# Token-mixing products of a vision tower split into 64x64 quarters, with TensorE's middle stage written out

### What does this kernel compute?

```python
def _toeplitz_mix(v, pos, zero, neg):          # v: (b, h, n, d), d = 64, h = 8 heads
    a = jnp.concatenate([zero, pos[:, :n - 1], jnp.zeros((h, 1), v.dtype), neg[:, :n - 1][:, ::-1]], axis=-1)
    af = jnp.fft.rfft(a, n=m, axis=-1)
    vf = jnp.fft.rfft(v, n=m, axis=-2)
    y = jnp.fft.irfft(af[None, :, :, None] * vf, n=m, axis=-2)
    return y[:, :, :n, :]
...
u = jax.nn.silu(jnp.einsum('nbe,fe->nbf', x, u_w) + u_b)
v = jax.nn.silu(jnp.einsum('nbe,fe->nbf', x, v_w) + v_b)
y = _toeplitz_mix(vh, pos, zero, neg)
out = u * y
return jnp.einsum('nbf,ef->nbe', out, o_w) + o_b + query
```

### What was edited?

A 128x64 product with 128 moving columns, half of them multiplied with zeros, becomes two 64x64 products with 64 columns, one for each image: rows of the array by image, columns by head. All results of image 0 of an item go to one PSUM bank and those of image 1 to another, where before each tile had a bank. Both banks are opened ahead of the first product and announced by the last two products. VectorE's multiplication reads a bank per image in place of a bank per tile, with the same number of elements. TensorE's middle stage has no engine loop any more: all four turns are written out.

```diff
             def gated(g, j):
 
                 was_read(dve, g, "u", j, KG // 2 - 1)
-                for t in range(H):
-                    made(dve, g, "mix", j, t)
-                    uT = uyT_s[:, :, t * P:(t + 1) * P]
-                    dve.tensor_tensor(uT, uT, ps[:, b_bank("mix", j, t), :].rearrange("p (c m) -> p c m", c=KG),
+                for i in range(2):
+                    made(dve, g, "mix", j, i)
+                    uT = uyT_s[:].rearrange("p c (t i m) -> p i t c m", t=H, i=2)[:, i]
+                    dve.tensor_tensor(uT, uT, ps[:, b_bank("mix", j, i), :].rearrange("p (t c m) -> p t c m", t=H, c=KG),
                                       ALU.mult).then_inc(b_read["mix"], 1)
...
             def mix(g, j):
 
+                banks = [open_bank(g, "mix", j, i) for i in range(2)]
                 for t in range(H):
                     at_least(pe, v_silued, item(g, j) * H + t + 1)
-                    b = open_bank(g, "mix", j, t)
                     for c in range(KG):
                         for h in range(2):
-                            head = 2 * c + h
-                            ins = pe.matmul(ps[64 * h:64 * h + 64, b, c * P:(c + 1) * P],
-                                            v_s[:, t, head * MIX_HD:(head + 1) * MIX_HD], mix_w[:, head, :],
-                                            start=True, stop=True)
-                    ins.then_inc(b_made["mix"], 1)
+                            for i in range(2):
+                                head, image = 2 * c + h, slice(64 * i, 64 * i + 64)
+                                ins = pe.matmul(ps[64 * h:64 * h + 64, banks[i], (t * KG + c) * 64:(t * KG + c + 1) * 64],
+                                                v_s[image, t, head * MIX_HD:(head + 1) * MIX_HD],
+                                                mix_w[image, head, image], start=True, stop=True)
+                                if (t, c, h) == (H - 1, KG - 1, 1):
+                                    ins.then_inc(b_made["mix"], 1)
...
-            pipeline(pe, B_TURNS, B_PER, b_steps, peel=2)
+            pipeline(pe, B_TURNS, B_PER, b_steps, peel=B_TURNS)
```

### What did one profiled run look like?

One profiled execution on the slowest core, in us unless ns is written; L12 is line 12 of the kernel. 1 busy time (PEld: TensorE's weight loads), 2 busy tenths in 40 slices (PEclk: granted clock), 3 DMA queues, 4 the chain that ended last, 5 costly groups with the idle time before them and its releaser, 6 DMA issues. The chain is left out here.

```text
span 1473.8 us, 31063 instructions
## 1 busy us (share of the span) xinstructions
PE 1382.8 (94%) x10512; PEld 1210.5 (82%) x10512; DVE 766.9 (52%) x2184; ACT 634.3 (43%) x1314; POOL 684.4 (46%) x903
## 2 busy tenths in 40 slices
PE   7999999984999999999999999988999999999990
PEld 6888888873787788888888888767999999999990
DVE  5778777752256865555555554653333333333330
ACT  1665666552233233333333332212555565555550
POOL 5445444421344755454444443540555555555552
PEclk9999999995999999999999999999999999999995
DMA  8432232204200211111111111263555555555558
GB/s 311 156 129 90 89 100 96 103 15 153 115 15 31 77 45 50 47 55 54 50 46 46 46 43 47 80 222 97 89 100 100 97 98 99 99 100 96 100 86 126
DMA packets 87887, 132.43 MB, mean 90 GB/s; under 512 B 12896, under 2 KB 73440, under 8 KB 87008
## 3 DMA queue, kind: packets, MB, share of 16 engines
q1 hardware_dynamic: 52128, 84.88, 17.8%
q0 software_dynamic: 31040, 41.96, 16.5%
q10 hardware_dynamic: 4608, 4.20, 0.8%
HBM read 77.90 MB, written 57.29 MB: 92 GB/s over the span
## 5 line engine op out<-in xcount | busy, mean ns | idle before, releaser
L1664 PE MATMUL ps<-fc_w 128*128 128x128 f32 x2304 | 280.9, 275 | 0.3 <-ACT fc_w L989 0.3
L1664 PEld LDWEIGHTS ps<-fc_w 128*128 128x128 f32 x2304 | 268.7, 192 | 0.5 <-ACT fc_w L989 0.5
L1391 DVE TENSOR_TENSOR uv_w<-uv_w,ps 128x256 f32<-128x256 f32 x144 | 60.6, 421 | 259.2 <-ACT uv_w L1007 259.2
L849 POOL DMA_INDIRECT out<-o_w,work x72 | 111.9, 1554 | 133.6 <-DVE o_w L1400 130.7
L999 ACT ACTIVATE fc_w<-expert_gu 128x1024 f32 x144 | 152.2, 1057 | 38.0 <-issue 38.0
L849 POOL DMA_INDIRECT odd_out<-o_w,work x72 | 112.0, 1556 | 94.7 <-DVE o_w L1400 88.0
L831 POOL DMA_INDIRECT rows_dram<-work,to_rows x128 | 128.1, 1001 | 51.2 <-issue 51.2
L1681 PE MATMUL ps<-expert_d,uv_w 128*128 x576 | 148.3, 380 | 0.2 <-DVE uv_w L1391 0.2
L764 POOL TENSOR_TENSOR b_var<-b_mv,eps_col 128x2 f32<-128x2 f32 x48 | 9.8, 204 | 255.7 <-DVE b_mv L1142 255.5
L1548 PE MATMUL ps<-work,sh_gu 128*128 128x256 f32 x512 | 118.6, 392 | 4.6 <-DVE work L1219 4.6
L1548 PE MATMUL ps<-expert_d,fc_w 128*128 128x256 f32 x512 | 116.5, 386 | 2.3 <-ACT expert_d L938 2.3
(11 more groups left out here) (203 smaller groups left out, 2610.6 us busy)
## 6 DMA issues: line engine op xcount, KB each, us to landing
work<-rows_dram SPq DMA_DIRECT2D x144, 144.0 KB, 2.6
expert_gu<-in_x SPq DMA_DIRECT2D x32, 384.0 KB, 3.7
expert_gu<-in_xT SPq DMA_DIRECT2D x32, 384.0 KB, 3.1
h_dram<-work ACTq DMA_DIRECT2D x32, 128.0 KB, 1.7
work<-h_dram SPq DMA_DIRECT2D x32, 128.0 KB, 2.8
out<-work SPq DMA_DIRECT2D x32, 128.0 KB, 2.4
odd_out<-work SPq DMA_DIRECT2D x32, 128.0 KB, 2.4
expert_d<-in_expert_d SPq DMA_DIRECT2D x1, 4096.0 KB, 14.4
```

Of the source, the lines that this page charges most:

```text
L849: pool.indirect_dma_start(out if j % 2 == 0 else odd_out, bass.IndirectOffsetOnAxis(ap=xg[:, j % XG, ID:ID + 1].bitcast(I32), axis=0), y[: ...
L1391: dve.tensor_tensor(hT[:, j % G].rearrange("p k t -> p (k t)"), act_g[:, j % G, :], ps[:, b, FE:2 * FE], ALU.mult).then_inc(d_read["gu"], 1)
L1664: ins = pe.matmul(ps[:, b, c * P:(c + 1) * P], w_now[:, j % 2, k, c * P:(c + 1) * P], xgT[:, j % G, k, :], start=(k == 0), stop=(k == KD - 1))
```

### How fast was the old version?

| | |
|---|---|
| time, median of 3 | 1473.29 us (1472.98 to 1474.43) |
| profiled execution | 1475.53 us, span 1473.8 us |
| TensorE matmul (PE) busy | 1382.8 us, 94% |
| TensorE weight load (PEld) busy | 1210.5 us, 82% |
| VectorE (DVE) busy | 766.9 us, 52% |
| ScalarE (ACT) busy | 634.3 us, 43% |
| GpSimd (POOL) busy | 684.4 us, 46% |
| mean granted TensorE clock | 0.972 |

### Did it help?

Run time went down by 0.51%.

The kernel takes 1466.47 us (median of 6 runs, 1465.49 to 1468.18) against 1473.74 us for the kernel before beside it (1472.98 to 1475.75). The ratio is 0.9949, 95% interval 0.9939 to 0.9959: 7.3 us less by the medians.

A forecast was written before the change was run, and what follows sets the result against it. TensorE was taken to bound the kernel: 0.50 us less mixing an item, 8 us over 16 items, less perhaps 1 us at the stage's ends and nothing from unrolling, gave 1466.3 us, range 1459 to 1473 us.

The forecast's parts named there:

- TensorE sets the pace: Middle stage: TensorE, busy 94% of the span, sets the pace, so time taken off it comes off the end nearly in full.
- The mixing was forecast at 1.47 us an item: Mixing products on TensorE: 64 passes at 23 ns, 0.50 us less an item, 8 us over 16 items.
- No new wait was forecast inside the step: Steady middle stage: no idle time recorded ahead of the mixing products; only perhaps 1 us lost, at the stage's ends.
- The ends of the stage: Ends of the middle stage, where TensorE waits for other engines: perhaps 1 us of the 8 us gain is lost.
- Writing out was forecast to bring nothing: TensorE's middle-stage loop: unrolling brings nothing, as code written out runs no faster; steps are 39.26 us either way.
- VectorE gets both banks only at the end of the mixing: End of the mixing: costs nothing, because the output product that needs VectorE's result comes some products later.
- The slower kernel: Mixing: a quarter's weight load costs as much as a 128x64 tile's; 36 ns a pass, 5 us more, 1478.5 us; slower 0.07.
- The group of 32x64 products with its 22 ns a pass: Small-product group on TensorE: 22 ns a pass where streaming asks for 15; 64-row tiles expected near it, at 23 ns.
- the jump is free: Engine loop's jump back on TensorE: already hidden, since the step across it is 39.26 us, like the written-out one.

### Why was the prediction right in its time and wrong in its parts?

The main cause of the measured outcome: TensorE sets the pace of the middle stage, and the 64x64 products, ordered so that neighbours use different row halves of the array, shorten its mixing from 1.90 to 1.29 us an item, measured from its start to the start of the following product. The step from item to item went from 39.26 to 38.66 us, and the kernel from 1473.7 to 1466.5 us. When the same products were issued with all of one image ahead of all of the other, the step was 39.20 us and the kernel took 1472.9 us (one run). The order is shown to be what counts. That the row halves make it is argued, as each image also has a PSUM bank of its own.

- **TensorE sets the pace, so what it saves comes off the end.** Right in the steady part: nine steps in a row gave 5.46 us, 0.61 each, the same as the mixing lost.
- **The mixing was forecast at 1.47 us an item, 23 ns a pass, 0.50 us saved.** Right in kind, too small in size. The forecast counted the mixing before at 1.97 us, the length of its record; from its start to the next product it was 1.90. Where nothing disturbed it (transposes reordered, so that the router product did not wait) the mixing took 1.09 us, 17 ns a pass, and 0.81 us was saved. The group of 32x64 products with its 22 ns a pass, from which the forecast was taken, was slower.
- **No new wait was forecast inside the step.** Wrong: 0.20 us of the 0.81 goes back in every item, as the router product now waits for ScalarE's copy of its transposed input. It ended 0.67 us before it was needed and now 0.05 us before. With the transposes in the other order the step was 38.46 us and the kernel took 1464.2 us.
- **The ends of the stage were forecast to lose 1 us.** Mis-sized. From the first mixing to the last, 15 steps gave 6.2 us where 15 times 0.607 is 9.1, so the ends lost 2.9. Three steps of the filling gave nothing, because TensorE waits there for VectorE's ranking of the experts (4.3 us in all, 2.4 before), and the last step grew by 0.60 us: 0.8 us more of waiting for VectorE's normalisation and 0.65 us of stretched products behind it, where the granted clock was 0.51 over seven us and 0.76 before, against 0.81 us less of mixing.
- **Writing out was forecast to bring nothing.** This is the step whose reasoning failed. With the old mixing it is true: 1472.89 against 1473.14 us. But with the 64x64 products and the engine loop kept, the kernel took 1471.3 us, 4.8 more than with all turns written out. The jump back, which cost nothing before, then made its step 4.6 us longer: one branch took 3.4 us, TensorE's array stood idle for 2.7 us, and at a granted clock of 0.50 for the next 3.3 us the products behind the gap took 1.7 us more. The loop's body had grown from 208 to 240 passes an item. Growing it in the same way with 128x64 products issued twice, and no 64x64 products at all, gave the same stall (a branch of 3.7 us, 4.1 us on the step). The prediction read "the jump is free" from a body that the change makes larger.
- **VectorE gets both banks only at the end of the mixing.** Forecast to cost nothing, and right: no wait for it stands in the steady steps, and its multiplication takes 682 ns on average where it took 685.
- **The slower kernel was to come from 64x64 passes of 36 ns each.** It did not happen, not even with all of one image ahead of the other (1.84 us over 64 passes, 29 ns).

The sum came out because the errors cancelled: a gain of 0.60 us in place of 0.50 an item is 1.6 us more over 16 items, and the ends took 1.9 us more than forecast. The writing-out moved nothing against the loop before; it kept the 64x64 products from losing some 4 to 5 us at the jump.

The Trainium skill, page "TensorEngine Tiling (Array Packing)", section "Key Properties", says that tiles of the array load weights and multiply independently of each other. The traces agree, on condition of the order: 17 ns a pass with neighbouring products on different rows, 29 ns with the row halves one after the other. The same section says that a change of tiling mode drains the engine. What it costs is small here: with the wait for ScalarE out of the way, the full-array router product starts 1.09 us after the mixing, and 64 passes at 15 ns, were streaming the only limit, are 0.98 us (an estimate), so at most some 0.1 us is left. The weight loads pause 0.17 us ahead of every mixing, before the change and after it; whether that is the drain is not shown.

### What carries over to other kernels?

Here the small products gained only when neighbouring ones used different parts of the array; before splitting, write down in which order the parts, and the banks, come. When a step on the pacing engine gets shorter, look at each copy on another engine that it used to cover: here 0.67 us of slack was not enough for a step 0.81 us shorter. And the price of an engine loop depended on its body's size: a jump that was free cost 4 to 5 us once a change had added instructions, so code in the loop and the loop itself have to be judged together.

### What did the runs show of the hardware that was not expected?

- The same 64 passes of 64x64x64 took 1.84, 1.49 and 1.09 us with one change of rows in an item, three changes, and a change from each product to the next. The last has the router's wait removed.
- TensorE's jump back took at most 0.25 us with a body of 208 passes an item and 3.4 to 3.7 us with 240, four items a turn. After it TensorE had stood idle for 2.70 and 2.27 us, its granted clock was 0.50 and 0.54 for the next 3.3 us, and the fc1 products there took 8.81 and 8.86 us against 7.15: of the 4.6 us that the jump cost with the 64x64 products, 1.7 came through the clock.
- The kernel with the 64x64 products and that jump moved 3 instruction packets more than fully written-out code does (71 against 68), so a loop could fetch more code than no loop at all.
